# Attention on one core: the second quarter joined by accumulated transposes, the transfer adding the second half only, keys stored and loaded in 2 KB runs

### What does this kernel compute?

```python
q1 = _heads(x @ q1_w.T, B, S); k1 = _heads(x @ k1_w.T, B, S)
q2 = _heads(x @ q2_w.T, B, S); k2 = _heads(x @ k2_w.T, B, S)
v = _heads(x @ v_w.T, B, S)
attn1 = softmax(einsum('bhqd,bhkd->bhqk', q1, k1) / scale)
attn2 = softmax(einsum('bhqd,bhkd->bhqk', q2, k2) / scale)
out = einsum('bhqk,bhkd->bhqd', attn1 - lam * attn2, v)
```

### What was edited?

Three parts. (1) `turn` 1 of every tile transposes the second quarter of both maps, the second one accumulated onto the first in PSUM. (2) The DMA accumulates only the columns 1,024 to 2,047, GpSimd scales the second map in two pieces of 1,024 columns instead of 1,536 and 512, and the wait for the DMA moves from `turn` 1 to `turn` 2. GpSimd's own addition of the first quarter stays. (3) `kd` in DRAM is laid out by blocks of 512 tokens, so that a key row is stored and loaded in runs of 2 KB; each key load is split in two DMAs, one for each map.

```diff
-                        dst = (qd, kd)[m % 2][:, bass.ds(b * (H * DH) + ft * P, P), m // 2, bass.ds(c * BLK, BLK)]
-                        sp.dma_start(dst.rearrange("s p t -> p s t"), both[:, n % SLOTS, :, :].bitcast(F32)).then_inc(out_slot[n % SLOTS], 16)
+                        if m % 2 == 0:
+                            dst = qd[:, bass.ds(b * (H * DH) + ft * P, P), m // 2, bass.ds(c * BLK, BLK)].rearrange("s p t -> p s t")
+                        else:
+                            dst = kd[:, bass.ds(blk, 1), ft * P:(ft + 1) * P, m // 2, :].rearrange("s o p t -> p (s o) t")
+                        sp.dma_start(dst, both[:, n % SLOTS, :, :].bitcast(F32)).then_inc(out_slot[n % SLOTS], 16)
...
-SENT = S // 4
+DOUBLE = range(TPB)
...
-                sp.dma_start(k[r:r + DH, bass.ds(head % 2, 1), :, :].bitcast(F32).rearrange("p o m t -> p (o m) t"),
-                             kd[part, bass.ds(head * DH, DH), :, :]).then_inc(k_in, 16)
+                for m in range(2):
+                    sp.dma_start(k[r:r + DH, bass.ds(head % 2, 1), m, :].bitcast(F32).rearrange("p o (c t) -> p (o c) t", c=BPB),
+                                 kd[part, bass.ds(head // H * BPB, BPB), bass.ds(head % H * DH, DH), m, :].rearrange("c d t -> d c t"))\
+                      .then_inc(k_in, 16)
...
-                elif n == 1:
+                elif n == (2 if t in DOUBLE else 1):
                     pe.wait_ge(summed[t], i * 16 + 16)
...
-                    last = pe.transpose(p_t[n % 2][:, c, :], p[t][0][:, at:at + P], ident[:, :])
+                    twice = n == 1 and t in DOUBLE
+                    last = pe.matmul(p_t[n % 2][:, c, :], p[t][0][:, at:at + P], ident[:, :], start=True, stop=not twice, is_transpose=True)
+                    if twice:
+                        last = pe.matmul(p_t[n % 2][:, c, :], p[t][1][:, at:at + P], ident[:, :], start=False, stop=True,
+                                         is_transpose=True)
...
-                pool.tensor_scalar(p[t][1][:, SENT:S], p[t][1][:, SENT:S], coef[:, t:t + 1], 1.0, ALU.mult, ALU.mult).then_inc(scaled, 1)
-                pool.tensor_scalar(p[t][1][:, 0:SENT], p[t][1][:, 0:SENT], coef[:, t:t + 1], 1.0, ALU.mult, ALU.mult).then_inc(scaled, 1)
+                near, far = (slice(0, HALF), slice(HALF, S)) if t in DOUBLE else (slice(0, S // 4), slice(S // 4, S))
+                g0 = slice(0, S // 4)
+                pool.tensor_scalar(p[t][1][:, far], p[t][1][:, far], coef[:, t:t + 1], 1.0, ALU.mult, ALU.mult).then_inc(scaled, 1)
+                pool.tensor_scalar(p[t][1][:, near], p[t][1][:, near], coef[:, t:t + 1], 1.0, ALU.mult, ALU.mult).then_inc(scaled, 1)
...
-                pool.dma_start(p[t][0][:, SENT:S], p[t][1][:, SENT:S], accum_op=ALU.add).then_inc(summed[t], 16)
+                pool.dma_start(p[t][0][:, far], p[t][1][:, far], accum_op=ALU.add).then_inc(summed[t], 16)
                 pool.wait_ge(scaled, 2 * n + 2)
-                pool.tensor_tensor(p[t][0][:, 0:SENT], p[t][0][:, 0:SENT], p[t][1][:, 0:SENT], ALU.add).then_inc(joined, 1)
+                pool.tensor_tensor(p[t][0][:, g0], p[t][0][:, g0], p[t][1][:, g0], ALU.add).then_inc(joined, 1)
...
-    kd = dram("kd", [2, B * H * DH, 2, S])
+    kd = dram("kd", [2, NBLK, H * DH, 2, BLK])
```

More of the change, by code:

```diff
@@ L626, in half @@
                     if t == 0:
-                        pe.wait_ge(k_in, (i // BPB) * 64 + 64)
+                        pe.wait_ge(k_in, (i // BPB) * 128 + 128)
                 if not isinstance(i, int) or i or t or n >= 2:
```

### What does the profiler show before the change?

The page is one execution under the profiler, slowest core; times in us unless marked ns, Lnnn a source line. Parts: engine busy times, 40 slices in busy tenths (PEclk is TensorE's granted clock), DMA queues, the critical chain, the costliest instruction groups (busy, mean ns, idle before and its releaser), DMA issues. The chain is left out here.

```text
span 4966.3 us, 109545 instructions
## 1 busy us (share of the span) xinstructions
PE 4446.7 (90%) x31568; PEld 3292.9 (66%) x31568; DVE 3465.0 (70%) x7046; ACT 3304.9 (67%) x4730; POOL 2621.7 (53%) x3291
## 2 busy tenths in 40 slices
PE   8999788888888888888888888888897999999998
PEld 6888555555555555555556555555566999998766
DVE  4444599899888998899989998999895322221115
ACT  3333599889898998899989998999895111111111
POOL 2222477777777777777777777777772000000110
PEclk9999899999999999999999999999999999998999
DMA  7665688878888888888888888888875001004977
GB/s 277 204 203 195 156 171 173 181 161 172 166 180 170 169 173 176 174 171 169 180 171 170 174 177 177 167 172 177 179 155 140 34 30 38 34 30 142 282 219 279
DMA packets 492335, 815.48 MB, mean 164 GB/s; under 512 B 131315, under 2 KB 339187, under 8 KB 486144
## 3 DMA queue, kind: packets, MB, share of 16 engines
q0 software_dynamic: 89984, 423.99, 42.5%
q1 hardware_dynamic: 381184, 365.72, 26.3%
q10 hardware_dynamic: 21120, 25.17, 1.5%
HBM read 281.50 MB, written 160.71 MB: 89 GB/s over the span
## 5 line engine op out<-in xcount | busy, mean ns | idle before, releaser
L719 ACT ACTIVATE attend_p<-attend_p,attend_nmax 128x2048 f32<-128x2048 f32 x1024 | 2062.2, 2014 | 123.8 <-DVE attend_p L753 122.5
L651 PE MATMUL attend_p_t<-attend_ident,attend_p 128*128 128x128 f32 x8192 | 1311.1, 283 | 336.9 <-ACT attend_aT L710 210.7
L651 PEld LDWEIGHTS attend_p_t<-attend_ident,attend_p 128*128 128x128 f32 x8192 | 953.0, 142 | 929.3 <-issue 396.3
L632 PE MATMUL attend_p_s<-attend_k,attend_q 128*128 (+1 forms) x4096 | 1483.7, 444 | 31.8 <-DMA attend_q<-qd 21.5
L753 DVE TENSOR_SCALAR_CACHE_REDUCE attend_p<-attend_p_s,attend_low 128x1024 f32<-128x1024 f32 x1024 | 1310.2, 1279 | 73.9 <-PE attend_p_s L632 43.5
L753 DVE TENSOR_SCALAR_CACHE_REDUCE attend_p<-attend_p_s 128x1024 f32<-128x1024 f32 x1024 | 1244.9, 1216 | 77.3 <-PE attend_p_s L632 76.0
L710 ACT ACTIVATE attend_aT<-attend_p_t 128x512 f32<-128x512 f32 x1536 | 869.0, 598 | 212.4 <-PE attend_p_t L651 212.1
L820 POOL TENSOR_SCALAR attend_p<-attend_p,attend_coef 128x1536 f32<-128x1536 f32 x512 | 794.7, 1552 | 107.5 <-POOL attend_coef L817 107.5
L826 POOL TENSOR_TENSOR attend_p<-attend_p 128x512 f32<-128x512 f32 x512 | 805.1, 1572 | 0.0
L632 PEld LDWEIGHTS attend_p_s<-attend_k,attend_q 128*128 128x128 f32 x4096 | 633.7, 194 | 80.4 <-issue 36.1
L662 PE MATMUL attend_p_o<-attend_aT,attend_v 128*32 128x256 f32 x8192 | 570.4, 397 | 73.4 <-DMA attend_v<-vd 72.5
(11 more groups left out here) (167 smaller groups left out, 6356.6 us busy)
## 6 DMA issues: line engine op xcount, KB each, us to landing
attend_p<-attend_p POOLq DMA_DIRECT2D x512, 768.0 KB, 6.1
attend_k<-kd SPq DMA_DIRECT2D x128, 512.0 KB, 8.7
attend_q<-qd SPq DMA_DIRECT2D x2048, 32.0 KB, 3.0
qd<-project_both SPq DMA_DIRECT2D x64, 512.0 KB, 3.5
kd<-project_both SPq DMA_DIRECT2D x64, 512.0 KB, 2.8
experts_ewg<-in_wge SPq DMA_DIRECT2D x32, 704.0 KB, 6.4
experts_ewu<-in_wue SPq DMA_DIRECT2D x32, 704.0 KB, 7.9
shared_sxT<-xnt_d SPq DMA_DIRECT2D x16, 1024.0 KB, 4.8
```

Source lines behind the costliest of these rows:

```text
L632: last = pe.matmul(p_s[n % 2][:, c * 512:(c + 1) * 512], q[t][:, n // 2, :], k[:, bass.ds((i // BPB) % 2, 1), n // 2, at:at + 512].rearran ...
L651: last = pe.transpose(p_t[n % 2][:, c, :], p[t][0][:, at:at + P], ident[:, :])
L719: act.activation(p[t][m][:, :], p[t][m][:, :], ACT.Exp, bias=nmax[:, t, m:m + 1], scale=-1.0, accum_out=sums[:, t, m:m + 1]).then_inc(expd, 1)
```

### How fast was the old version?

| what | value |
|---|---|
| time, median of 3 (lowest to highest) | 4951.27 us (4946.64 to 4964.21) |
| profiled execution's own time, and its span | 4967.96 us, 4966.3 us |
| busy over the span: PE, DVE, ACT, POOL | 90%, 70%, 67%, 53% |
| 1400 to 1900 us, busy of 500: PE, DVE, ACT, POOL | 434.53, 454.64, 453.84, 379.24 us |
| 1000 to 3000 us: accumulating DMAs issued (one a tile) | 320 |
| accumulating DMA: size, median from issue to landing | 768 KB, 6.1 us |
| load of keys: four DMAs a head, each | 512 KB, 8.7 us |
| queue q0 (accumulating DMAs), 1800 to 1900 us | 63.5% of the 16 engines' time |
| queue q1 (q, k, v loads and stores), same stretch | 21.4% |
| mean DMA share, 1840 to 1845 us / 1885 to 1890 us | 0.80 / 1.18 |
| granted clock, 1840 to 1845 us / 1895 to 1900 us | 1.00 / 0.68 |

### What happened to the run time?

Faster: a run takes 2.4% less time than it did.

| | before | changed |
|---|---|---|
| median (lowest to highest), us | 4955.56 (4946.64 to 4964.21), 4 runs | 4832.09 (4829.06 to 4842.12), 4 runs |
| span of the profiled execution, us | 4966.3 | 4828.8 |

The ratio is 0.9755, with a 95% interval of 0.973 to 0.9779: 2.45% faster, about 123 us.

The account below looks back on a forecast made before the run. The prediction took TensorE to become the bound of the attention stage, at 6.0 to 6.1 us a tile. From 4951 us, 180 gained on waits and 130 lost to transposes gave 4900 us, range 4800 to 4990.

Parts of the forecast that it names:

- The wait for the accumulating DMA goes almost entirely: Attention stage, during key and v loads: the smaller accumulating DMA, its queue share falling from 64% to some 42%, hardly delays TensorE.
- The wait for `v`, which has one buffer, shrinks but stays; 1.5 us a head left, 180 us gained: Attention heads: TensorE still waits 1.5 us a head for v, with about 5.7 us a head or 180 us gained.
- Four more transposes take 0.6 us of TensorE; 130 us lost: Each attention tile: added transposes take about 0.6 us of TensorE; the tile lengthens by 0.25 us, losing 130 us.
- TensorE becomes the bound: Even part of a head: TensorE's work rises from about 5.3 to 5.9 us a tile, above the present 5.80.
- the delay passes on through half 3 of the odd tile: Odd attention tiles: half 3's lift follows its end without slack, so the delay passes on; 6.0 to 6.1 us a tile.
- The keys' layout costs next to nothing: Projection: the new key layout costs next to nothing; eight instead of four key issues a head fit in idle queue time.
- The transfer is issued about 0.5 us earlier: Each attention tile: the accumulating DMA, smaller by a third, is issued about 0.5 us earlier.
- It is needed one turn later: Each attention tile: TensorE needs the accumulating DMA's data one turn later than before.
- The sum: Whole kernel: 180 us gained from shorter waits against 130 us lost to transposes, 4951 - 180 + 130 = 4900 us.
- The case for a slower kernel: Full 0.6 us delay every tile, v wait stays: 256 us lost, 120 gained, about 5080 us; slower by over 0.5%: 0.22.

### Why the prediction had the main mechanism right and the gain too small

**Main cause.** The kernel became 123 us faster because the accumulating DMA moves 512 KB a tile instead of 768. The other parts of the change gave nothing: the new layout of the keys alone left the time as it was (ratio 1.0012), and the changed kernel with the wait moved back to turn 1 took 4838.85 us. In the kernel before, each head of 16 tiles lost 7.2 us while the keys and `v` of the next were loaded and the DMA engines were full (a mean share of 1.02 to 1.18 in the stretches of 5 us from 1865 to 1890); over 32 heads that is 230 us. With the smaller transfer and without the added transposes the kernel took 4741.97 us, 219 less than the 4960.87 us of before in the same call. The added transposes give 92 us of it back: with them (and keys as before) it took 4834.01 us. That leaves 127 us in this call, beside the 123 of the whole change. The two terms depend on each other: with the full transfer kept, the same transposes cost 58 us (5019.18 us), so that with them the smaller transfer is worth 185 us and not 219.

**"The wait for the accumulating DMA goes almost entirely": right.** 75.4 us of such waits in 2,000 us before, none after. The transfer lands 4.8 us after its issue instead of 6.1.

**"The wait for `v`, which has one buffer, shrinks but stays; 1.5 us a head left, 180 us gained": this step failed, in its size.** I saw one buffer and the load's 8 us, and took it that a wait must remain. In the traces from 1000 to 3000 us the load of `v` lands 4.2 us after its issue (median) instead of 7.7, and the wait is 0.1 us a head. The load is 256 KB in both, so its long landing had come from the full DMA engines and not from its size. The gain was 219 us by the run without the transposes, not 180. In that run, with tiles of 5.78 us, the load lands in 4.6 us and 0.7 us a head of this wait is left; in the changed kernel the longer tiles cover even that. The clock follows: while TensorE waited for `v` in the kernel before, the granted clock fell to 0.68 in the 5 us after, toward the lower of its two levels (1.2 and 2.4 GHz); in the changed kernel it is 1.00 in each stretch of 500 us from 900 to 3400. "TensorE: Matmul & The Clock Gate" of the Trainium skill says in Part 4 that the full clock doesn't engage for transposes. Here, with 20 of them a tile among the other matmuls, the granted clock is that same 1.00, so in this mix the trace shows no such loss.

**"Four more transposes take 0.6 us of TensorE; 130 us lost": too large.** The 0.60 us that the timeline gives to four transposes is from the first one's start to the last one's end, and each lasts 0.27. They start 0.11 us apart, so four more in the same stream cost 0.44 us. TensorE's busy time per tile agrees, with a rise of 0.41 us: 473.3 us of 500 at 6.00 us a tile is 5.68, and 453.1 of 500 at 2000/344 = 5.81 in the kernel without them is 5.27. "TensorE: Matmul & The Clock Gate" of the Trainium skill gives in Part 4 about 275 ns for one 128 x 128 transpose in a kernel, and this trace agrees (0.27 us, of f32); taken as the price of each it would be over twice too much.

**"TensorE becomes the bound": not as said; "the delay passes on through half 3 of the odd tile": right.** TensorE still idles 0.50 to 0.66 us before turn 0 of every second tile. A tile of the even part went from 5.80 to 5.99 us. TensorE works in program order, so the fold (small matmuls on the output of a pair of tiles) and half 3 (the last scores of the tile) come later behind the longer turn 1. VectorE's copy of half 3 starts 0.04 us behind it in both kernels, and VectorE now waits 0.48 us in each pair of tiles for the fold (80.8 us in 167 times), where in the kernel without the added transposes it waited in only 21 of 172. ScalarE then waits for VectorE's minimum, 0.33 us a tile. Against the 5.78 us of that kernel, 512 x 0.21 = 108 us are lost by the timeline; less its 22 us of waits for `v`, which the longer tiles cover, that is 86, beside 92 measured.

**"The keys' layout costs next to nothing": right.** With it alone the kernel took 4965.9 us beside 4960.87, a ratio of 1.0012 (0.9995 to 1.003).

**"The transfer is issued about 0.5 us earlier": wrong.** I counted the shorter first scaling and not the second one, which got longer by as much and also runs ahead of the issue. From the start of the first scaling to the issue it is 2.17 us in the kernel before and 2.17 us in the changed one (medians).

**"It is needed one turn later": true, and of no use.** With the wait moved back to turn 1 the kernel took 4838.85 us, ratio 0.9739 against 0.9755. The volume counted: with 256 KB a tile of extra accumulating transfer added, which no transpose waits for, it took 4948.99 us, and a head lost 3.5 us to the stall again. That run also burdens GpSimd, so it supports the volume and doesn't measure it. It also stays 18 us below the kernel before, though it has the added transposes, so how much is due to the DMA engines' load and how much to the shorter landing of the data that is waited for (4.8 us instead of 6.1) stays open.

**The sum.** I had 180 - 130 = 50 us; it was 219 - 92 = 127. Both terms erred to the same side, and their difference more than doubled. The case for a slower kernel was also added up wrongly: 256 us lost and 120 gained make 5087 us and not 5080.

### What carries over to other kernels?

Where several transfers land late in the same stretch, look for one cause before you price each wait by itself: here taking volume out of the largest shortened all of them, and a wait that seemed to belong to a single buffer vanished with the rest. Cost an added matmul by the distance between the starts of neighbours in the stream, not by the duration in its row or by the span of a group of four. When a change's net is the difference of two terms, say what the sum is with each at its other bound: errors of about 40 us in each more than doubled the result. When you count on an earlier issue, add up everything that the issuing engine does ahead of it.

### What did the runs show of the hardware that wasn't expected?

- An accumulating DMA of 2/3 the size made the load of `v`, in another queue, land in 4.7 us instead of 7.7, and the key loads of the same 512 KB in 5.8 instead of 8.7 (in the kernel with keys as before; with the new key loads `v` lands in 4.2). "DMA: Bandwidth & Descriptors" of the Trainium skill says, under "Issuing engines are not separate DMA queues", that DMAs of all issuing engines run on the same 16 engines and interleave; the trace agrees in that the loads, issued by SyncE, land sooner when GpSimd's transfer shrinks.
- Key rows loaded in runs of 2 KB in place of 16 KB, with twice as many DMAs, made no difference in time (ratio 1.0012, 0.9995 to 1.003).
- Transposes of f32 that accumulate in PSUM start at the same distance, 0.11 us, as plain ones in the same stream; the eight of a doubled turn run through without a gap (starts from 1801.26 to 1802.02 us).
- Slower tiles hid about half of their own cost where waits for transfers stood in the way: 0.21 us a tile, 108 us in all by the timeline, became 58 us in the kernel of before with doubled transposes.
